# Ternary weights and quantised rows transposed by DMA in place of TensorE, and projection splits spread over four batches

**Profiler page.** One profiled execution on the slowest core, in us unless ns is written; L12 is line 12 of the kernel. 1 busy time (PEld: TensorE's weight loads), 2 busy tenths in 40 slices (PEclk: granted clock), 3 DMA queues, 4 the chain that ended last, 5 costly groups with the idle time before them and its releaser, 6 DMA issues. The chain is left out here.

```text
span 2848.6 us, 40845 instructions
## 1 busy us (share of the span) xinstructions
PE 2648.1 (93%) x12927; PEld 1723.6 (61%) x12942; DVE 1800.9 (63%) x3484; ACT 1418.6 (50%) x2966; POOL 302.0 (11%) x402
## 2 busy tenths in 40 slices
PE   8999998889799996899999999998899999998898
PEld 6667664444488873677677777776555545443444
DVE  6767764535443335656756656756677787875786
ACT  5455443321033333355455455554577767674665
POOL 1111014002511104000000000000210111100000
PEclk9999998889899998999999999999999999999999
DMA  7654438422488874513223223221000000001100
GB/s 266 156 140 148 140 83 278 162 74 82 145 276 244 240 226 152 194 58 141 90 76 124 84 92 119 79 97 55 6 9 2 9 2 5 2 2 60 38 23 30
DMA packets 125649, 299.93 MB, mean 105 GB/s; under 512 B 15696, under 2 KB 38240, under 8 KB 124672
## 3 DMA queue, kind: packets, MB, share of 16 engines
q1 hardware_dynamic: 108576, 244.72, 26.0%
q0 software_dynamic: 16864, 52.65, 6.9%
HBM read 232.04 MB, written 68.96 MB: 106 GB/s over the span
## 5 line engine op out<-in xcount | busy, mean ns | idle before, releaser
L2714 DVE TENSOR_REDUCE x_neg_max<-bank 128x1 f32<-128x512 f32 x512 | 326.7, 683 | 92.9 <-PE bank L2558 92.5
L2665 ACT ACTIVATE x_weights<-bank 128x512 f32<-128x512 f32 x512 | 279.1, 600 | 128.5 <-PE bank L2569 123.6
L2068 ACT ACTIVATE a_probs<-bank,a_neg_max 128x128 f32<-128x128 f32 (+3 forms) x256 | 135.9, 531 | 207.6 <-DVE a_neg_max L2164 203.6
L1968 PE MATMUL bank<-a_x_high,a_weights 128*128 128x512 f32 x640 | 222.7, 412 | 14.2 <-issue 3.8
L123 PEld LDWEIGHTS bank<-all_ident,a_probs 128*128 128x128 f32 x1200 | 151.5, 140 | 84.3 <-issue 46.3
L123 PE MATMUL bank<-all_ident,a_probs 128*128 128x128 f32 x1200 | 193.4, 273 | 2.2 <-ACT a_probs_t L2060 2.2
L2060 ACT COPY a_probs_t<-bank 128x128 f32<-128x128 f32 (+3 forms) x256 | 107.4, 420 | 144.5 <-PE bank L123 143.9
L2003 PE MATMUL bank<-a_k_cols,a_q_cols 128*128 128x128 f32 (+3 forms) x512 | 176.7, 434 | 0.5 <-DVE a_q_cols L2113 0.3
L2032 PE MATMUL bank<-a_wo,a_att_high 128*128 128x512 f32 x512 | 162.1, 398 | 3.8 <-DVE a_q_cols L2113 2.9
L1689 DVE TENSOR_TENSOR moe_acc<-bank,moe_acc 128x512 f32 x79 | 54.6, 691 | 170.5 <-PE bank L1330 170.3
L1319 PE MATMUL bank<-moe_gh_cols,moe_item 128*128 128x256 f32 x632 | 152.3, 384 | 2.9 <-DMA moe_item<-moe_items 2.5
(11 more groups left out here) (422 smaller groups left out, 5494.0 us busy)
## 6 DMA issues: line engine op xcount, KB each, us to landing
a_weights<-split_qkv SPq DMA_DIRECT2D x80, 512.0 KB, 3.6
moe_item<-moe_items SPq DMA_DIRECT2D x79, 257.0 KB, 4.0
moe_item<-moe_items SPq DMA_DIRECT2D x79, 256.0 KB, 3.8
a_pieces<-split_qkv SPq DMA_DIRECT2D x36, 512.0 KB, 3.7
a_wo<-split_out SPq DMA_DIRECT2D x8, 2048.0 KB, 8.0
a_wo<-split_out SPq DMA_DIRECT2D x16, 1024.0 KB, 10.2
split_qkv<-x_qkv_parts SPq DMA_DIRECT2D x12, 1024.0 KB, 5.0
moe_items<-in_L_ffn_e_w POOLq DMA_DIRECT2D x40, 256.0 KB, 6.2
```

What stands on the lines that cost most here:

```text
L1968: last = pe.matmul(mm[g % 2], weight[:, k, :], x[:, k, :], start=n == 0, stop=n == 3 * KD - 1)
L2068: act.activation(probs[:, n % SLOTS, 0:t], sc[n % 4][:, 0:t], ACT.Exp, bias=neg_max[:, n:n + 1], accum_out=row_sum[:, n:n + 1]).then_inc(s ...
L2665: act.activation(weights[:, chunk % 2, k, :], weight_banks[slot % 2], ACT.Exp).then_inc(s.weight.free, 1)
L2714: dve.tensor_reduce(neg_max[:, g % 2, j, h:h + 1], score_banks[slot % 3], AX.X, ALU.max, negate=True) \
```

**Starting point.**

| | before |
|---|---|
| median of three runs | 2854.93 us |
| profiled execution's own time | 2850.31 us |
| its span in the trace | 2848.6 us |
| TensorE busy | 2648.1 us, 93% |
| VectorE, ScalarE busy | 63%, 50% |
| mean granted TensorE clock | 0.973 |
| DMA queues' packets | 299.93 MB, mean 105 GB/s |

**Task.**

```python
def _L0_xattn_ref(teacher_logits, teacher_features, Wq, bq, Wk, bk):
    query = jnp.einsum('bnc,dc->bnd', teacher_features, Wq) + bq
    key = jnp.einsum('bnc,dc->bnd', teacher_features, Wk) + bk
    energy = jnp.einsum('bnd,bmd->bnm', query, key)
    attention = jax.nn.softmax(energy, axis=-1)
    return jnp.einsum('bln,bmn->blm', teacher_logits, attention)
...
def _quant_weight(w):                       # w_gate, w_up [2048, 512], w_down [512, 2048]
    scale = jnp.mean(jnp.abs(w)) + EPS
    return jnp.clip(jnp.round(w / scale), -1.0, 1.0), scale
def _quant_act(x):
    s = jnp.max(jnp.abs(x), axis=-1, keepdims=True) / 127.0 + EPS
    return jnp.clip(jnp.round(x / s), -128.0, 127.0), s
def _qlinear(x, w):
    wq, ws = _quant_weight(w)
    xq, xs = _quant_act(x)
    return jnp.einsum('bsi,oi->bso', xq, wq) * xs * ws
gate = jax.nn.silu(_qlinear(x, w_gate))
up = _qlinear(x, w_up)
return _qlinear(gate * up, w_down)
```

**Modification.** The eighths are no longer turned in the mixture of experts: its loads, transposes, copies and stores of them go. Instead the ternary weights go from DRAM to SBUF in transposing DMAs, eight for each weight, issued by SyncE: gate and up where the whole loads stood, down at the start of the last stage. There, each tile's quantised inner rows are transposed from SBUF to SBUF by one DMA; the transposes on TensorE and ScalarE's copies go. The wait for the weights stands ahead of the last stage's first product. In cross-attention 0 the splits become three in each of four batches, in the last batch ahead of the additions.

```diff
-    SPLITS, EACH = (HEADS1 + 2 * KV_HEADS1) // 2, (HEADS1 + 2 * KV_HEADS1) // 2 // (B - 1)
+    SPLITS, EACH = (HEADS1 + 2 * KV_HEADS1) // 2, (HEADS1 + 2 * KV_HEADS1) // 2 // B
...
             def add_out(b):
                 for j in range(NT):
+                    if b == B - 1 and j < EACH:
+                        low_half(b * EACH + j)
...
                     tile_statistics(dve, st, j, x)
-                    if b < B - 1:
-                        u = b * EACH + j
...
+                    if b < B - 1 and j < EACH:
+                        low_half(b * EACH + j)
...
-            for q in range(TURNS):
-                sp.wait_ge(*emptied(("eighth", q)))
-                sp.dma_start(packed.turned[q], eighths_t[:, q % 2, :]).then_inc(s.eighth_out[q % 2], 16)
-                if q + TURN_SLOTS < TURNS:
-                    load_eighth(q + TURN_SLOTS)
...
-                if TURNS_FIRST + t < TURNS:
-                    turn_eighth(TURNS_FIRST + t)
...
-                if TURNS_FIRST + t < TURNS:
-                    copy_eighth(TURNS_FIRST + t)
...
-            sp.dma_start(m.gate[:].bitcast(BF16).rearrange("p (g n) -> p g n", g=EIGHTHS),
-                         packed.turned[0:EIGHTHS].rearrange("g p n -> p g n")).then_inc(s.ternary_in, 16)
+            load_turned(sp, m, packed, 0, m.gate)
             sp.wait_ge(s.rot_ready, 4 * UNITS)
-            sp.dma_start(m.up[:].bitcast(BF16).rearrange("p (g n) -> p g n", g=EIGHTHS),
-                         packed.turned[EIGHTHS:].rearrange("g p n -> p g n")).then_inc(s.ternary_in, 16)
-            sp.wait_ge(s.ternary_in, 32)
+            load_turned(sp, m, packed, 1, m.up)
...
+def load_turned(sp, m, packed, i, to):
+
+    for g in range(EIGHTHS):
+        sp.dma_start(to[:].bitcast(BF16)[:, g * EIGHTH:(g + 1) * EIGHTH].rearrange("p (c n) -> p c n", n=P), packed.ternary[i, g], transpose=True) \
+          .then_inc(m.ternary_in[i], 16)
...
+            load_turned(sp, m, packed, 2, w.down_rows)
...
+            for t in range(LAST + 1):
+                sp.wait_ge(s.h_ready, t + 1)
+                if t >= 2:
+                    sp.wait_ge(s.mm.full, t - 2 + 1)
+                sp.dma_start(quant_ht[:, t % 2], quant_h[:, t % 2, :], transpose=True).then_inc(s.turned_in[t % 2], 16)
+                if t >= 4 and t % 2 == 0:
+                    store_rows(t - 4)
...
-                        for n in turns(t, c):
-                            pe.wait_ge(w.down_in[n // 4], 16)
-                            pe.wait_ge(s.down_free[n % 2], n // 2 + 1)
-                            turn_tile(pe, mm[n % 2].bitcast(BF16), w.quant_down[:, n // 4, n % 4 * 512:(n % 4 + 1) * 512], ident_b[:], 4) \
-                                .then_inc(s.down_full[n % 2], 1)
...
+                    pe.wait_ge(m.ternary_in[2], EIGHTHS * 16)
                 if t >= 2:
                     pe.wait_ge(s.mm.free, t - 2 + 1)
+                    pe.wait_ge(s.turned_in[slot], (t - 2) // 2 * 16 + 16)
...
-                if 1 <= t <= LAST + 1:
-                    pe.wait_ge(s.h_ready, t)
-                    for half in range(2):
-                        n = h_bank(t - 1, half)
-                        pe.wait_ge(s.tq.free, n + 1)
-                        at = half * INNER // 2
-                        turn_tile(pe, tq[h_slot(t, half)].bitcast(BF16), quant_h[:, other, at:at + INNER // 2],
-                                  ident_b[:], KI // 2).then_inc(s.tq.full, 1)
...
             turn_x(0, 0)
+            for i in range(2):
+                pe.wait_ge(m.ternary_in[i], EIGHTHS * 16)
             pipeline(pe, step)
...
-                if 1 <= t <= LAST + 1:
-                    for half in range(2):
-                        act.wait_ge(s.tq.full, h_bank(t - 1, half) + 1)
-                        act.copy(quant_ht[:, other, half * KI // 2:(half + 1) * KI // 2, :],
-                                 blocks_of(tq[h_slot(t, half)].bitcast(BF16), KI // 2)).then_inc(s.tq.free, 1)
```

More of the change, by code:

```diff
@@ L618, in cross_attention_0 @@
     DQ = 128
-    SPLITS, EACH = (HEADS1 + 2 * KV_HEADS1) // 2, (HEADS1 + 2 * KV_HEADS1) // 2 // (B - 1)
-    assert EACH == NT
+    SPLITS, EACH = (HEADS1 + 2 * KV_HEADS1) // 2, (HEADS1 + 2 * KV_HEADS1) // 2 // B
     ta_at = numbered([("x", 0, j) for j in range(NT)] + ["w"] + [("c", 0, j) for j in range(NT)]
@@ L785, in _ @@
                     exponentials(b + 1)
-                for u in range(b * EACH, min((b + 1) * EACH, SPLITS)):
+                for u in range(b * EACH, (b + 1) * EACH):
                     act.wait_ge(s.qkv_rows_in[u % 2], (u // 2 + 1) * 16)
@@ L814, in scale, with low_half @@
                        .then_inc(s.probs_ready, 1)
+            def low_half(u):
+                dve.wait_ge(s.qkv_high, u + 1)
+                dve.tensor_tensor(qkv_parts[:, u % 2, :, 1], qkv_rows[:, u % 2].rearrange("p k (c n) -> p c k n", c=2),
+                                  qkv_parts[:, u % 2, :, 0].bitcast(F32), ALU.subtract).then_inc(s.qkv_low, 1)
             def add_out(b):
                 for j in range(NT):
+                    if b == B - 1 and j < EACH:
+                        low_half(b * EACH + j)
                     n = mm_at["out", b, j]
@@ L823, in add_out @@
                     tile_statistics(dve, st, j, x)
-                    if b < B - 1:
-                        u = b * EACH + j
-                        dve.wait_ge(s.qkv_high, u + 1)
-                        dve.tensor_tensor(qkv_parts[:, u % 2, :, 1], qkv_rows[:, u % 2].rearrange("p k (c n) -> p c k n", c=2),
-                                          qkv_parts[:, u % 2, :, 0].bitcast(F32), ALU.subtract).then_inc(s.qkv_low, 1)
+                    if b < B - 1 and j < EACH:
+                        low_half(b * EACH + j)
                 dve.drain()
@@ L900, in __init__ @@
         self.mixed = nc.dram_tensor("moe_mixed", (SPARE * TOKENS, LATENT), F32, kind="Internal").ap()
-        self.turned = nc.dram_tensor("ternary_turned", (2 * EIGHTHS, P, EIGHTH), BF16, kind="Internal").ap()
         self.ternary = nc.dram_tensor("ternary", (WEIGHTS, EIGHTHS, P, EIGHTH), BF16, kind="Internal").ap()
@@ L973, in mixture_of_experts @@
     LATER = 2
-    TURNS, TURN_SLOTS, TURNS_FIRST = 2 * EIGHTHS, 4, 4
     EIGHTHS_ALL = WEIGHTS * EIGHTHS
@@ L982, in mixture_of_experts @@
                      + [("rows", B - 1, h) for h in range(HALVES)] + ["gates"]
-                     + [("turn", n) for n in range(AHEAD + 1)] + ["scale"] + [("turn", n) for n in range(AHEAD + 1, TILES)]
-                     + [("eighth", q) for q in range(TURNS_FIRST)]
-                     + [key for t in range(T) for key in [("sums", t)] + [("eighth", q) for q in (TURNS_FIRST + t,) if q < TURNS]])
+                     + [("turn", n) for n in range(AHEAD + 1)] + ["scale"] + [("turn", n) for n in range(AHEAD + 1, TILES)] + [("sums", t) for t in range(T)])
     lg_at = numbered([(kind, b) for b in range(B) for kind in ("router", "logits")] + ["rank", "const", "sum"]
@@ L1045, in mixture_of_experts @@
         ternary = w.down[:].rearrange("p k n -> p (k n)").bitcast(BF16).rearrange("p (i n) -> p i n", i=2)
-        eighths = w.core[:].rearrange("p k n -> p (k n)").bitcast(BF16).rearrange("p (i n) -> p i n", i=TURN_SLOTS)
-        eighths_t, ident_b = ternary, sb("ident_b", [P, P], BF16)
-        s.eighth_in, s.eighth_out = [sem(f"eighth_in_{i}") for i in range(TURN_SLOTS)], [sem(f"eighth_out_{i}") for i in range(2)]
         abs_sum, abs_total, inv_scale = sb("abs_sum", [P, WEIGHTS, EIGHTHS]), sb("abs_total", [P, WEIGHTS]), sb("inv_scale", [P, WEIGHTS])
@@ L1149, in _ @@
                     stored += 1
[L1150 to L1159, removed]
             for t in range(stored, SPARE):
                 store_tile(t)
-            for q in range(TURNS):
-                sp.wait_ge(*emptied(("eighth", q)))
-                sp.dma_start(packed.turned[q], eighths_t[:, q % 2, :]).then_inc(s.eighth_out[q % 2], 16)
-                if q + TURN_SLOTS < TURNS:
-                    load_eighth(q + TURN_SLOTS)
-            for i in range(2):
-                sp.wait_ge(s.eighth_out[i], TURNS // 2 * 16)
         @block.tensor
@@ L1348, in _ @@
                 output(i)
[L1350 to L1356, removed]
             for t in range(T):
@@ L1437, in normalise @@
                 last.then_inc(s.normalised, 1)
[L1439 to L1449, removed]
             for t in range(T):
@@ L1464, in _ @@
             dve.wait_ge(w.loaded, w.loads)
-            dve.tensor_copy(ident_b[:], m.ident[:])
             dve.tensor_tensor(w.up_b[:], w.up_b[:], w.core_b[:], ALU.add)
@@ L2400, in cross_attention_1 @@
         s.var_ready, s.rstd_ready = sem("var_ready"), sem("rstd_ready")
-        w_q, w_kv, w_out, s.ternary_in = sem("w_q"), sem("w_kv"), sem("w_out"), sem("ternary_in")
+        w_q, w_kv, w_out = sem("w_q"), sem("w_kv"), sem("w_out")
         block = ctx.enter_context(nc.Block())
@@ L2836, in ternary_ffn @@
     LAST, CARRIED = B * NT - 1, (B - 1) * NT
```

(71 more changed lines are left out.)

**After the run.** The edit saved 1.6% of the run time.

The changed kernel takes 2807.42 us, the median of four runs (2805.70 to 2809.74), against 2854.99 us for the kernel before in the same session. The ratio of the means is 0.9837, with a 95% interval of 0.9817 to 0.9857. It is 47.6 us faster. The forecast was 2817 us.

The account below looks back on a forecast made before the run. TensorE was taken to set the pace in all three places, with ScalarE's copies and a few DMA waits in its loop. 15 + 4 + 17 + 9 - 3 - 4 = 38 us off gave 2817 us, range 2795 to 2862 us.

Parts of the forecast that it names:

- A step of the last stage falls from 12.12 to about 11.1 us, 15 us in all: Last stage: without the inner rows' turn on TensorE and ScalarE's copies, steps shorten, saving 15 us over 16 tiles.
- Four microseconds for the down weight's turns: Last stage, first two steps: the down weight's turns leave them, saving 4 us more.
- Three microseconds back at the end: Very end: nothing hides the trip of the DMA that replaces turn and copies, costing 3 us.
- Four microseconds for weights that come late: Last stage's start: 4 us allowed for a late start, as transposing DMAs of gate and up might be slow.
- The way to a slower kernel: Last stage: eighths take some 6 us each, gate and up come 57 us late; near 2875 us; slower given 0.17.
- half the plain rate: Gate and up's loading: sixteen transposes may run at about half the plain load's rate before they delay anything.
- Seventeen microseconds at the end of the mixture: End of mixture of experts: without turned eighths and the 8.42 us idle, sums follow every 2.7 us, saving 17 us.
- Nine microseconds in cross-attention 0: Cross-attention 0: three splits a batch mostly remove TensorE's 3.79 us wait; last batch gives some back; 9 us saved.

**Why the prediction was right, and which of its terms were mis-sized.**

The forecast was 2817 us, 38 us off, in the three places where the gain was found; measured are 47.6 us. TensorE sets the pace in all three, and the cause of the gain is that it lost less time there: to gaps and the slower matmuls behind them in cross-attention 0 (17.9 us in the traces), to a stop and to the turns of the eighths at the end of the mixture of experts (12.1 us), and to its own transposes and ScalarE's copies in the last stage (17.0 us). Taken alone, spreading the splits gave 19.0 us, leaving the eighths out of the mixture gave 12.2 us, and putting the inner rows back on TensorE cost 9.6 us. The down weight's turns make about 5 us more in the traces. The largest single part is the smallest edit, the splits. That the total came near is in part luck: the mixture's term was 5 us too large, while cross-attention's was 9 us and the late weights' 4 us on the other side.

- *A step of the last stage falls from 12.12 to about 11.1 us, 15 us in all.* An undisturbed step fell to 10.72 us, as TensorE has no idle time left in it. From the first down product to the last of the regular steps, thirteen steps, the kernel with the inner rows back took 157.6 us and the changed kernel 142.6 us: 15.0 us. The sum is right, but of two errors: the step fell further, and four steps remained at 11.3 to 12.2 us because VectorE set them. The mechanism was right: with sixteen idle transposes added to each step of the changed kernel, a step took 11.61 us, so the turn on TensorE is worth 0.89 us. The other 0.51 us to the step of before are ScalarE's copies and the wait behind them by difference; that part was not put back alone.
- *Four microseconds for the down weight's turns.* From the first product to the third tile's first product, the kernel before took 23.7 us; with the weight by DMA and the inner rows still on TensorE it took 18.7 us. That is 5.0 us.
- *Three microseconds back at the end.* From the last quantisation's end to the last down product, before took 2.1 us and after 4.6 us, 2.5 us more. The product itself ran 5.30 us, at a granted clock of 0.59 in its first 2.4 us, behind 4.7 us of idle time; before, behind 0.96 us of idle time, the clock stayed at 1.00 and its fifteen recorded matmuls took 3.40 us. Over the whole tail the stage lost about 2.3 us.
- *Four microseconds for weights that come late.* There were none. A transposing DMA of an eighth was issued in a median of 1.31 us and landed, by the medians, 3.7 to 4.1 us after its issue, so gate and up were there some 13 us before the first product. The way to a slower kernel supposed 6 us for each eighth; no run shows such a time, and the eighths followed each other at less than a quarter of it. The forecast also left room for half the plain rate, from one load of 2 MB in 14.9 us; that row alone does not give it, but the two loads of before ran side by side, landing 9.3 and 14.9 us after their issue, so the 39 us were room enough. The Trainium skill, page Advanced Engine Details and Errata, section X-Bar Transpose (TRN2), says that transposing DMAs are as fast as regular ones. This case's windows differ: gate and up moved at 176 GB/s while they were transposed, and at 323 GB/s in the plain loads of before, with the DMA engines 96% and 92% busy. The kernel had room for the slower rate.
- *Seventeen microseconds at the end of the mixture.* This step failed, in both of its prices. It put the 8.42 us that TensorE idled down to ScalarE being held with the eighths. Without the eighths the idle time stayed, 6.92 us in the kernel where they alone were left out and 8.35 us in the changed one. The view named ScalarE's copy of an eighth as what ended the wait, and it did, but that copy had itself waited 9.52 us for something else. And it priced a turned eighth at up to a microsecond of TensorE; yet undisturbed sums followed each other every 2.67 us with an eighth's turn behind each and every 2.66 us without. The eighths still cost 12.2 us. About half of that is a second stop, of 3.01 us at the ninth sum, with slower matmuls behind it: the two steps there took 6.72 and 4.86 us. Both measured kernels that turn the eighths there have it, and none of the five that do not.
- *Nine microseconds in cross-attention 0.* This term was mis-sized by half. It went by the idle time of 3.8 us, which came in each of three batches, less something for the last. The mechanism was right, ScalarE was held by the fourth split, though mostly by waiting 2.80 us for the load of its rows and only 1.04 us by the split. What was missing is the clock: in the trace of before TensorE's granted clock is 0.50 behind the gap, the context's projections took 5.71 and 5.67 us instead of 3.70 us, and behind the third gap the mixing took 16.98 us instead of 14.00 us. These are 7 us more, and the last batch, with three splits of its own, gave back about 1 us. With the splits spread alone the kernel before took 2834.94 us against 2853.89 us. The Trainium skill, page TensorE: Matmul & The Clock Gate, Part 1, describes a gate that gives TensorE half its clock when it has been idle; the trace agrees, with 0.50 in the window behind the gap and 1.00 where the gap is gone.

**What to carry to other kernels.**

Price an idle gap of TensorE with the matmuls behind it: compare their duration with the same matmuls elsewhere and read the granted clock of the window, for here a gap of 3.7 to 3.8 us cost 2 to 3 us more there. A row that ends a wait is not yet its cause; look at what that row's engine waited for, and whether a second engine stands still at the same time. A transpose by DMA pays where a step has room for its trip, here 4.3 us in a step of 10.7 us, and the price is what is exposed at the end, here 2.5 us.

**What the runs showed that was not expected.**

Transposing DMAs issue slowly, and nothing but the last one was waited for: SyncE spent a median of 1.31 us on each eighth of 256 KB and of 1.84 us on each tile's inner rows, 512 KB, where a plain load of 2 MB had taken it 0.37 and 0.57 us. Every one of the sixteen transposes of inner rows landed 4.3 to 4.7 us after its issue. The output's stores between them took a median of 3.7 us to land instead of 2.8 us. They move in small packets: those under 512 B rose from 15,696 to 73,712.

At the end of the mixture ScalarE and VectorE stand still at the same time for several microseconds, in the kernel before and in every variant. In the two kernels with the eighths this comes at the third sum, with a shorter stop at the ninth; in the five without them it comes once, at the fifth sum, and 32 more instructions on ScalarE left it there. Its cause was not found. That it keeps to its place in the program speaks for something in the program itself; the instructions of the other engines were not varied.
